# Attention's residual and norm placed among the experts' last half steps in a two-block transformer kernel

## What was changed

In turns 1 to 3 both batches' turn, residual, centre, square, variance and norm run from half step 27 on, between half steps, with bank 6 for the second batch instead of bank 1; the shifts and the previous turn's `final` follow them on VectorE. In turn 0 the same code runs without half steps. The local layer's projections of tiles 0 to 2 are no longer interrupted; the previous turn's last transposes come after tile 0, and the wait for their copies before the third projection of tile 1. Seven `kept_awake` fillers are left out: two around batch 0, one and four around batch 1. SyncE issues the first batch's reorder ahead of spreads 13 to 15. GpSimd's outer products wait for the last `shifted` instead of the last attention output. Its two fills of padding for the next turn move from the turn's start: `stack` behind the outer products, `va` behind the second attention's quotients.

```diff
@@ SyncE
+                turns[i]["order_heads"](0)
                 if i > 0:
                     for n in (13, 14, 15):
                         turns[i - 1]["weights_spread"](n)
-                turns[i]["order_heads"](0)
                 turns[i]["order_heads"](1)
@@ GpSimd, pair_turn
+            def stack_padded():
                 nc.gpsimd.memset(stack[:, :, :, 51:SLOT], 0.0)
+            def values_padded(i):
                 nc.gpsimd.memset(va[:, :, :, :], 0.0).then_inc(s_padded, 1)
-                pool.wait_ge(s_padded, of(s_padded, 1))
+                pool.wait_ge(s_padded, 2 * i + 1)
...
+                if i == 0:
+                    stack_padded()
+                    values_padded(0)
                 pool.wait_ge(s_projection_out, of(s_projection_out, 2))
...
-                pool.wait_ge(s_l_output, of(s_l_output, NB * LAYERS))
+                pool.wait_ge(s_shifted, of(s_shifted, 2 * NB * LAYERS))
                 pool.wait_ge(s_c_k_feature, of(s_c_k_feature, 1))
                 for t in range(T):
                     nc.gpsimd.tensor_tensor(
...
                         ALU.mult).then_inc(s_c_outer, 1)
+                if i + 1 < TURNS:
+                    stack_padded()
...
                 nc.gpsimd.tensor_scalar(xT[:, :], xT[:, :], bog[:, :], None, ALU.add).then_inc(s_bias_added, 1)
+                if i + 1 < TURNS:
+                    pool.wait_ge(s_c_quotient, of(s_c_quotient, T))
+                    values_padded(i + 1)
@@ TensorE, attention
                     back_A(1)
+                    experts(27)
+                    result_A(0)
+                    experts(29)
+                    centre_pe(xT, 0, 3, s_stream, NB + 1)
+                    experts(30)
+                    var_pe(1, 0, 3)
+                    experts(31)
+                    result_A(1)
+                    experts(33)
+                    centre_pe(xT, 1, 6, s_stream, NB + 2)
+                    experts(34)
+                    var_pe(1, 1, 6)
                     experts(STEPS)
-                    result_A(0)
-                    kept_awake(1, 6)
-                    centre_pe(xT, 0, 3, s_stream, NB + 1)
-                    var_pe(1, 0, 3)
-                    if before:
-                        before["final_turned"]()
-                    kept_awake(1, 6)
@@ TensorE, local
-                            if l == 0 and t == 1 and before:
-                                before["final_copied"]()
-                            if l == 0 and t == TPB:
-
-                                result_A(1)
-                                kept_awake(1, 0)
-                                centre_pe(xT, 1, 1, s_stream, NB + 2)
-                                var_pe(1, 1, 1)
-                                kept_awake(4, 0)
-                            project(l, t)
+                            if l == 0 and t == 1:
+                                pe.wait_ge(s_normal, of(s_normal, NB + 2))
+                                if before:
+                                    before["final_turned"]()
+                            project(l, t, before if l == 0 else None)
@@ ScalarE, attention
-                    experts(STEPS)
+                    experts(29)
+                    squared(1, 0, 3)
+                    experts(33)
                     log_exp()
-                    squared(1, 0, 3)
                     norm_act(1, 0, 3)
-                    if before:
-                        before["final_stored"]()
+                    squared(1, 1, 6)
+                    norm_act(1, 1, 6)
@@ ScalarE, local
                         projected(0)
                         if l:
                             log_exp()
+                        elif before:
+                            before["final_stored"]()
                         projected(1)
-                        if l == 0:
-                            squared(1, 1, 1)
                         inverse(0)
-                        if l == 0:
-                            norm_act(1, 1, 1)
@@ VectorE, attention
                     quotient_A(1)
+                    experts(29)
+                    stream_A(0)
+                    experts(32)
+                    stream_A(1)
+                    experts(34)
+                    normal_A(0)
+                    normal_A(1)
                     experts(STEPS)
                     if before:
                         before["final"]()
-                    stream_A(0)
-                    normal_A(0)
@@ VectorE, local
                         rotated(1)
                         rotated(2)
-                        if l == 0:
-
-                            stream_A(1)
                         scaled(0, l)
                         scaled(1, l)
                         rotated(3)
-                        if l == 0:
-                            normal_A(1)
                         scaled(2, l)
                         scaled(3, l)
```

More of the change, by code:

```diff
@@ L546, in _ @@
             pool.wait_ge(s_setup, SET)
+            def stack_padded():
+                nc.gpsimd.memset(stack[:, :, :, 51:SLOT], 0.0)
+            def values_padded(i):
+                nc.gpsimd.memset(va[:, :, :, :], 0.0).then_inc(s_padded, 1)
+                pool.wait_ge(s_padded, 2 * i + 1)
+                for e in range(2):
+                    last = nc.gpsimd.memset(va[:, :, e, 9 * e + DH:9 * e + DH + 1], 1.0)
+                last.then_inc(s_padded, 1)
             def pair_turn(i):
@@ L555, in of @@
                     return PER_TURN[s.num] * i + n
-                nc.gpsimd.memset(stack[:, :, :, 51:SLOT], 0.0)
-                nc.gpsimd.memset(va[:, :, :, :], 0.0).then_inc(s_padded, 1)
-                pool.wait_ge(s_padded, of(s_padded, 1))
-                for e in range(2):
-                    last = nc.gpsimd.memset(va[:, :, e, 9 * e + DH:9 * e + DH + 1], 1.0)
-                last.then_inc(s_padded, 1)
+                if i == 0:
+                    stack_padded()
+                    values_padded(0)
                 pool.wait_ge(s_projection_out, of(s_projection_out, 2))
@@ L791, in result_A @@
                     for t in range(TPB * bb, TPB * bb + TPB):
-                        last = tr(bank[3 - 2 * bb][:, 128 * t:128 * t + 128], x_tok[:, t, :], ident)
+                        last = tr(bank[3 + 3 * bb][:, 128 * t:128 * t + 128], x_tok[:, t, :], ident)
                     last.then_inc(s_a_result_turned, 1)
@@ L834, in attention, with project @@
                     back_A(1)
-                    experts(STEPS)
-                    result_A(0)
-                    kept_awake(1, 6)
-                    centre_pe(xT, 0, 3, s_stream, NB + 1)
-                    var_pe(1, 0, 3)
-                    if before:
-                        before["final_turned"]()
-                    kept_awake(1, 6)
-                def project(l, t):
+                    experts(27)
[10 more added lines that the diff above has]
+                    var_pe(1, 1, 6)
+                    experts(STEPS)
+                def project(l, t, before=None):
                     pe.wait_ge(s_shifted, of(s_shifted, 2 * NB * l + t // TPB + 1))
@@ L847, in project @@
                         n = 3 * t + part
+                        if n == 5 and before:
+                            before["final_copied"]()
                         if n >= 6:
@@ L1295, in attention, with local @@
                     A(osum[:, T - 1, :], bank[7][:, 0:256], ACT.Copy).then_inc(s_a_sums_out, 1)
-                    experts(STEPS)
+                    experts(29)
+                    squared(1, 0, 3)
+                    experts(33)
                     log_exp()
-                    squared(1, 0, 3)
                     norm_act(1, 0, 3)
-                    if before:
-                        before["final_stored"]()
-                def local():
+                    squared(1, 1, 6)
+                    norm_act(1, 1, 6)
+                def local(before):
                     for l in range(LAYERS):
@@ L1479, in _ @@
                 turns[i]["attention"](before)
-                turns[i]["local"]()
+                turns[i]["local"](before)
                 turns[i]["linear"](turns[i + 1] if i + 1 < TURNS else None)
@@ L1638, in stream_A @@
                     dve.wait_ge(s_a_result_turned, of(s_a_result_turned, bb + 1))
-                    V.scalar_tensor_tensor(out=xT[:, cols(bb)], in0=bank[3 - 2 * bb][:, cols(bb)], scalar=tg[:, 0:1],
+                    V.scalar_tensor_tensor(out=xT[:, cols(bb)], in0=bank[3 + 3 * bb][:, cols(bb)], scalar=tg[:, 0:1],
                                            in1=xT[:, cols(bb)], op0=ALU.mult, op1=ALU.add).then_inc(s_stream, 1)
                 def normal_A(bb):
-                    normal(1, bb, 3 - 2 * bb, fT)
+                    normal(1, bb, 3 + 3 * bb, fT)
                     dve.wait_ge(s_normal, of(s_normal, NB + bb + 1))
```

## The computation

```python
# B, N, D = 8, 256, 128; ln = layer norm without affine
x = x + tanh(g_xattn[0]) * softmax_attention(ln(x), ctx)          # 16 heads of 8, result reshaped (b, h, n, d) -> (b, n, h*d)
x = x + tanh(g_ffn[0])   * local_transformer(ln(x))               # 2 layers: shift_token, local attention (8 heads of 64,
                                                                  # window 64), shift_token, layer norm, gated GELU
x = x + tanh(g_xattn[1]) * causal_linear_attention(ln(x), ctx)    # keys' outer products with values, running sums
x = x + tanh(g_ffn[1])   * experts(ln(x))                         # shared expert + 32 experts of width 64, top 8 by sigmoid

def shift_token(t):                # second half of the channels comes from the token before
    t1, t2 = split(t, 2, axis=-1)
    return concat([t1, pad(t2, one token in front)[:, :-1]], axis=-1)
```

## Baseline

| | us |
|---|---|
| median of 3 runs | 1287.26 (1285.71 to 1287.83) |
| the profiled execution | 1279.74, its span 1277.9 |
| TensorE matmul busy | 1069.2 (84%) |
| VectorE busy | 763.8 (60%) |
| ScalarE busy | 544.3 (43%) |
| GpSimd busy | 229.5 (18%) |
| chain that ended last | TensorE 60%, VectorE 26%, ScalarE 9%, issue 4% |

### One profiled run, no edit

How to read it: one execution, slowest core, us unless ns; L and a number is a source line. 1 busy time by engine, 2 the same in 40 slices (tenths; PEclk the granted TensorE clock), 3 DMA queues, 4 the chain that set the end, 5 groups by cost and what they waited for, 6 DMA issues and landing times.

```text
span 1277.9 us, 17657 instructions
## 1 busy us (share of the span) xinstructions
PE 1069.2 (84%) x6708; PEld 618.6 (48%) x6708; DVE 763.8 (60%) x1569; ACT 544.3 (43%) x1060; POOL 229.5 (18%) x248
## 2 busy tenths in 40 slices
PE   4888888877998898887799888887789888888788
PEld 3445646543343564654343465564534346466422
DVE  3847384466856738455775655735567564663566
ACT  3464354433444355434253446342525344535221
POOL 3014041220003205031000412321100040322100
PEclk9899999988999999998899999999989999999889
DMA  8120000001221000000012000000111200000021
GB/s 240 33 35 1 1 1 1 1 1 36 60 54 30 1 2 1 1 1 29 24 52 50 25 1 1 2 1 0 35 34 51 42 1 1 1 1 1 1 91 51
DMA packets 60868, 31.72 MB, mean 25 GB/s; under 512 B 38189, under 2 KB 51184, under 8 KB 60784
## 3 DMA queue, kind: packets, MB, share of 16 engines
q1 hardware_dynamic: 59684, 30.42, 8.9%
q10 hardware_dynamic: 972, 0.16, 0.1%
q0 software_dynamic: 128, 0.01, 0.0%
HBM read 28.02 MB, written 2.36 MB: 24 GB/s over the span
## 4 chain that ended last, share of the span: by engine, by line
PE 60%; DVE 26%; ACT 9%; issue 4%; ACTq 0%; DMA 0%; DVEq 0%
PE bank L1122 4%; PE bank L1129 4%; PE bank L952 4%; PE bank L852 4%; PE bank L1025 3%; PE bank L938 3%; PE bank L1133 3%; PE bank L912 3%; PE bank L773 2%; PE bank L983 2%; DVE mx L1737 2%; PE bank L953 2%; PE bank L631 2%; PE bank L671 2%; DVE mx L1608 2%
## 5 line engine op out<-in xcount | busy, mean ns | idle before, releaser
L573 POOL TENSOR_TENSOR arena<-arena,rot 128x256 f32<-128x256 f32 x64 | 52.5, 821 | 594.8 <-ACT arena L1325 594.8
L671 PE MATMUL bank<-cf 128*128 128x512 f32 x208 | 99.9, 604 | 0.0
L1928 DVE SCALAR_TENSOR_TENSOR arena<-bank,vcol,wb 128x512 f32<-128x512 f32 x64 | 48.1, 751 | 82.1 <-ACT arena L1450 55.3
L852 PE MATMUL bank<-w_qkv,hT 128*128 128x512 f32 x192 | 88.7, 601 | 7.8 <-DVE hT L1634 5.1
L1277 ACT ACTIVATE PT<-bank 128x512 f32<-128x512 f32 x128 | 69.5, 595 | 59.0 <-PE bank L758 58.8
L1450 ACT ACTIVATE arena<-bank,vhalf 128x512 f32<-128x512 f32 (+1 forms) x68 | 46.7, 687 | 103.7 <-PE bank L1122 103.7
L1608 DVE TENSOR_REDUCE mx<-bank 128x2 f32<-128x512 f32 x128 | 81.5, 684 | 8.2 <-PE bank L730 8.1
L1129 PE MATMUL bank<-nT,w_u 128*128 128x512 f32 x128 | 74.5, 666 | 4.2 <-DVE arena L1942 4.2
L1382 ACT ACTIVATE PT<-bank 128x320 f32<-128x320 f32 x128 | 48.8, 433 | 64.9 <-PE bank L938 64.9
L1122 PE MATMUL bank<-nT,w_g 128*128 128x512 f32 x128 | 73.7, 659 | 0.0
L1737 DVE TENSOR_REDUCE mx<-bank 128x2 f32<-128x384 f32 (+1 forms) x96 | 53.2, 597 | 33.8 <-PE bank L912 33.8
(11 more groups left out here) (231 smaller groups left out, 2226.8 us busy)
## 6 DMA issues: line engine op xcount, KB each, us to landing
wb<-w_dram SPq DMA_DIRECT2D x128, 128.0 KB, 2.9
w_qkv<-in_L_ffn_wqkv SPq DMA_DIRECT2D x2, 768.0 KB
x_tok<-in_x SPq DMA_DIRECT2D x4, 256.0 KB, 3.0
c_tok<-in_ctx SPq DMA_DIRECT2D x4, 256.0 KB, 3.8
order_dram<-att SPq DMA_DIRECT2D x16, 64.0 KB, 4.1
x_tok<-order_dram SPq DMA_DIRECT2D x8, 128.0 KB, 2.2
out<-o_out SPq DMA_DIRECT2D x4, 256.0 KB, 2.3
w<-in_L_ffn_w SPq DMA_DIRECT2D x2, 341.0 KB
```

Of the source, the lines that this page charges most:

```text
L573: nc.gpsimd.tensor_tensor(qk_s[:, m, :, 0:h2], qk[:, m, :, h2:LD], tab[:, :, 0:h2].to_broadcast([128, LH, h2]), ALU.mult)
L671: mm(bank[to][:, :], mean, cf[:, 0:512], start=True, stop=True)
L852: mm(bank[proj[n % 6]][:, :], hT[:, :, :].rearrange("p b n -> p (b n)")[:, 128 * t:128 * t + 128], w_qkv[:, l, INNER * part:INNER * part + ...
```

## A guess before measuring

TensorE was taken as nearly full among the half steps, with holes before projecting and waits on the chain to remove. Gains 19 + 1 + 2 + 4.4, about 27 us, gave 1260 us, 8 in 10 within 1249 to 1272.

## On the chip

Run time went down by 0.81%.

| | us |
|---|---|
| before, same chip | 1286.49 median of 4 (1284.24 to 1287.83) |
| changed | 1276.18 median of 4 (1273.88 to 1278.32) |
| ratio | 0.9919, 95% interval 0.9899 to 0.9939 |
| profiled execution of the changed kernel | 1278.32, span 1276.5 |

The change makes the kernel 0.8% faster, about 10 us. The forecast was 26 us less, 1260 in a range of 1249 to 1272, so the time lies outside it. Of the 3.7 us between its span and the first one's, 3.4 lie ahead of the last heads' turn of turn 0.

What follows compares the result with a forecast made beforehand.

Steps and rivals of the forecast that it cites:

- the norms: Both norms among the last experts' half steps: projecting runs through, 19 us over three turns, plus 1 us in turn 0.
- GpSimd's wait: Outer products waiting for the last shift: at most 3 us over four turns, counted as 2 since they run into the norm.
- The reorder: Second batch's reordered result lands just in time behind the last spreads; turn 0's projecting slips from 83.66 to about 89.
- The paddings: Memset moved away from the sigmoid frees L1896, 1.70 against 0.23 us, on the chain three times: 4.4 us.

Runs made afterwards that it cites:

- the first one's: The first profile of the unchanged kernel before, one of its quickest executions: 1279.74 us at a granted clock of 0.970.

## Review

### Why the prediction was right about the norms and wrong about GpSimd's wait

**What decided the result.** The kernel got 10 us faster (1286.49 to 1276.18) where 26 were forecast, because GpSimd's later outer products take back about 60% of what the rest gains. With only their wait put back, the changed kernel took 1259.0 us, a ratio of 0.9798 to before against 0.9919 with the new wait: 15.6 us. The wait alone, put into the kernel before, made that slower by a ratio of 1.0058 (1.0039 to 1.0078), 7.5 us (1292.12 us). Without the new wait the forecast of 1260 would have been met, but by luck: the norms gave 26.5 us where 20 were forecast, and that covers the 6.4 us forecast for wait and paddings.

**The step that failed: what the wait is worth.** It was counted as a gain of 2 us and cost 15.6. The prediction saw that the products stretched two copies to 3.6 us, that TensorE in its filler waited only 0.76 us for them, and counted 2 us of gain, with the remark that the products would now run into the norm. That remark was not priced. The products last 1.92 to 1.95 us each, four in a row. Started behind the shift at 1164.62, the fourth begins at 1170.38, in the same hundredth of a microsecond as VectorE's affine step of the norm, which then takes 2.07 us instead of 0.41. Before it there is no filler: TensorE idled 2.71 us instead of 1.05. It then worked at a granted clock of 0.61 for 4.4 us, so its 12 passes took 4.54 us instead of 2.86. From the last output added to the last layer added that turn took 17.1 us instead of 14.8. With the products started later still, behind the affine step, nothing in this stretch is blocked and it takes 13.75 us. That accounts for the turn: 13.75, and 1.66 for the blocked affine step, and 1.68 for the passes at the lower clock, make 17.09. So the two blocked copies, which cost 1.03 us a turn with TensorE's filler under them, were swapped for a block of 1.66 us without filler and for as much again in lost clock.

This is what the Trainium skill says in "SBUF — State Buffer", section "Who interferes with whom": of a GpSimd instruction and a VectorE one that both need the shared port pair, the one that issues second fully blocks. The traces agree: the copy, the affine step and the sigmoid's sum each went back to 0.28, 0.41 and 0.23 us whenever no GpSimd work lay across them. The same section of the Trainium skill says that a VectorE instruction with one SBUF input, outside the two-port modes, isn't blocked; here the norm's multiplication ahead of the affine step (L1551, one input from PSUM, one from SBUF) kept its 0.42 us while a product ran.

**Two parts of the change add up badly.** In turns 0 to 2 the padding of `stack` now follows the products at once, and the affine step waited for the last product and for this padding too: 2.79 us. The stretch took 19.2 us in turn 0, 17.8 in turn 1 and 19.1 in turn 2; the block was the same in all three, but the 12 passes behind it took 4.54 us in turn 1 and 5.49 in turns 0 and 2, so the difference is clock. In turn 3, which pads nothing, it took 17.1, as with the wait alone, so the norms add nothing in this stretch. The wait costs 13.0 us there in the changed kernel and 9.2 alone. These 3.8 us are about half of the 8.1 by which its price in the changed kernel (15.6) exceeds the price alone (7.5). The other half lies outside this stretch, where the changed kernel ran at a lower clock (a mean of 0.942 over the span with the new wait, 0.957 with the old one). What lowers the clock there was not tried by itself and stays open, and no run has the norms and the later wait without the paddings.

**The norms: right mechanism, size too small.** It was forecast that projecting would begin only about 1 us sooner and then run through, 6.5 us a turn for turns 1 to 3 and 1 us for turn 0, 20 us in all. In the traces projecting began 0.76 us sooner after the last heads' turn in two of the three turns (20.19 against 20.95 us), and 2.45 in the other. From there to the fourth tile turned the changed kernel took 14.8 us against 20.9, or 21.8 in the turn where TensorE's clock fell in the old hole. With the norms alone (and the reorder's new place) the kernel took 1259.73 us, 26.5 less. By stretches of its trace that is 24.8 us in turns 1 to 3, 8.3 a turn, and a loss of 0.8 in turn 0, where a gain of 1 was forecast. The estimate that the half steps would absorb 4.5 us was close: 5.3 us lay between the last half step and projecting before, none lie there now, and with projecting 0.76 us sooner the half steps ended 4.6 us later. TensorE did stall 2.01 us for the first residual, and its clock then fell in turns 2 and 3, which cost part of the possible gain; in the turn without that fall (18.50 us from heads to projecting, against 20.19) 1.7 us more were kept.

**The reorder.** Forecast was that the second batch's read would land just in time in turns 1 to 3, and that turn 0's projecting would slip by 5.3 us, from 83.66 to about 89. In the last turn the read was issued at 1007.05 and its tiles were turned at 1013.51 without a wait. In turn 0 TensorE waited 3.91 us for the read, and projecting began 6.1 us later after the last heads' turn; filling the hole gave 5.8 us of it back.

**The paddings: right in size, one cost left out.** Forecast were 4.4 us; alone they gave 4.8 (ratio 0.9963, 0.9945 to 0.9981), with the sigmoid's sum at 0.23 us instead of 1.70 in all three turns. Left out was that the moved padding holds up the affine step, 0.79 us instead of 0.41, 1.1 us over three turns. Together with the norms no further gain could be told from none.

### What to carry to other kernels

When work of one engine blocks another, moving its start may only move the block to the operation that lies there next. Here three starts of the same products each blocked another VectorE operation, and the changed kernel took 1259.0, 1276.2 and 1272.2 us with them. List what VectorE will do for the whole length of the moved work, here four GpSimd products of 1.95 us, and ask of each operation whether TensorE has filler behind it. A block of 3 us behind filler was cheaper here (1.0 us a turn) than one of 1.7 us in front of a bare wait (3.3 us, half of it clock).

Serial work of a next stage pays when it is put among the last steps of a loop, even where TensorE is nearly full there, if that closes a hole later on: here 6 us a turn of the projections' hole, and a sooner start, against stalls of 2 us.

### What the runs showed of the hardware

- A VectorE operation blocked by GpSimd waited to the end of the instruction that ran: it took 2.07 us where it met a whole product of 1.92 us, and 2.79 us where a padding of 0.80 us followed that product at once, so the VectorE operation didn't get in between those two. Two copies in a row, with the products started earlier, each did get in behind one product (1.69 and 1.95 us); what decides between the two cases no run shows.
- Two inputs in SBUF suffice to be blocked: the residual L1715 took 1.74 to 1.89 us instead of 0.485 when the products were started behind the affine step. The section of the Trainium skill named above ("SBUF — State Buffer", "Who interferes with whom") says that a VectorE instruction with two SBUF inputs contends with a GpSimd one that reads SBUF; the traces agree.
- The granted clock fell to 0.52 behind an idle time of TensorE of 2.01 us between dense stretches, and to 0.61 behind one of 2.71 us. In turn 1 of the same kernel no such fall came behind the wait of 2.01 us, and from heads to projecting it took 18.50 us instead of 20.19. Ahead of the matmuls that follow the affine step, a wait of 2.71 or 3.44 us was followed by a fall in all eight turns that had one (changed kernel, wait alone), and one of 1.05 or 1.43 us in none of the 24 turns of the other six traces.
- Ten executions of the unchanged kernel spread from 1278.9 to 1287.3 us, with a mean granted clock of 0.970 at the quick end and 0.960 at the slow one. One profile against one profile gave 1.4 us for a change whose medians differ by 10.3.
